# Layernorm epilogue of a linear-attention plus soft-MoE layer: two token tiles handled as one pair instead of two merged sequences

## What was changed

Tiles of a pair are handled in one list of 14 segments (`epiA_pair_segs`). The statistics tile `st8` is laid out so that the same quantity of both tiles lies in neighbouring columns, and the small operations (mean, scaled square, ln, exp, l2 factor) work on two columns at a time. The negated variance is made by two VectorE `tensor_tensor` operations on two columns instead of one `scalar_tensor_tensor` for each tile. The wide VectorE multiplications and additions work on both tiles at once, with the 1024-element weight rows repeated by a broadcast access pattern. The wide ScalarE operations stay one for each tile. The copy of a tile out of PSUM waits for that tile's matmuls alone (`peo_tile`). The positions at which the list is cut between the stages, and the table classes, are set anew.

```diff
+            peo_tile[tile64] = peO.n
...
-                W(raw, "sc", peO)
+                W(raw, "sc", peO, peo_tile[t64a])
...
+                sc.activation(out=stp(MEAN), in_=stp(S1), func=AF.Identity,
                               scale=-INV_C)
...
-                v.scalar_tensor_tensor(out=st(par, NVAR), in0=st(par, MEAN),
-                                       scalar=st(par, MEAN), in1=st(par, S2C),
-                                       op0=ALU.mult, op1=ALU.subtract)
+                v.tensor_tensor(out=stp(10), in0=stp(MEAN), in1=stp(MEAN), op=ALU.mult)
+                v.tensor_tensor(out=stp(NVAR), in0=stp(10), in1=stp(S2C), op=ALU.subtract)
...
+            lnw_bc = lnw_b[:, :].unsqueeze(1).broadcast_to([128, 2, C])
...
-                v.tensor_tensor(out=tA[:, par, :], in0=tB[:, par, :], in1=lnw_b[:, :], op=ALU.mult)
-                v.tensor_tensor(out=tB[:, par, :], in0=tA[:, par, :], in1=lnb_b[:, :], op=ALU.add)
-                v.tensor_tensor(out=tA[:, par, :], in0=tB[:, par, :], in1=x_tm[:, ti, :], op=ALU.add)
-                v.reduce_sum(out=st(par, S1), in_=tA[:, par, :], axis=AX.X)
+                v.tensor_tensor(out=tA[:, :, :], in0=tB[:, :, :], in1=lnw_bc, op=ALU.mult)
+                v.tensor_tensor(out=tB[:, :, :], in0=tA[:, :, :], in1=lnb_bc, op=ALU.add)
+                v.tensor_tensor(out=tA[:, :, :], in0=tB[:, :, :],
+                                in1=x_tm[:, t0:t0 + 2, :], op=ALU.add)
+                v.reduce_sum(out=st(0, S1), in_=tA[:, 0, :], axis=AX.X)
+                v.reduce_sum(out=st(1, S1), in_=tA[:, 1, :], axis=AX.X)
...
-        CCLS = ["N", "N", "N", "N", "L", "L", "N", "N", "N", "N", "N", "N",
-                "L", "L", "N", "N", "N", "N", "L", "L", "N", "N", "L", "L"]
+        CCLS = ["N", "N", "N", "L", "N", "N", "N", "L", "N", "N", "N", "L", "N", "L"]
```

The segments of the new list are 0 and 1 copies out of PSUM, 2 variance, 3 rstd and first scaling (`f_a1`), 4 weight, bias, residual (`f_e34`), 5 statistics, 6 variance, 7 second norm (`f_a2`), 8 and 9 stores, 10 variance, 11 third norm (`f_a3`), 12 gamma and beta (`f_e9`), 13 l2 factor (`f_a4`). The main loop:

```diff
-            crun(c01, 2, 4)
+            crun(c01, 2, 3)
             EMIT("G", lambda: emit_stage(b + 1, 0))
-            crun(c01, 4, 8)
+            crun(c01, 3, 5)
             EMIT("N", lambda: emit_stage(b + 1, 1, 0))
-            crun(c01, 8, 12)
+            crun(c01, 5, 7)
             EMIT("N", lambda: emit_stage(b + 1, 1, 1))
-            crun(c01, 12, 18)
+            crun(c01, 7, 9)
             EMIT("G", lambda: emit_stage(b + 1, 2, 0))
-            crun(c01, 18, 20)
+            crun(c01, 9, 11)
             EMIT("G", lambda: emit_stage(b + 1, 2, 1))
-            crun(c01, 20, 22)
+            crun(c01, 11, 12)
             EMIT("N", lambda: emit_stage(b + 1, 3, 0))
-            crun(c01, 22, 24)
+            crun(c01, 12, 14)
             EMIT("L", lambda: emit_ffn(0))
             EMIT("L", lambda: emit_ffn(1))
-            crun(c23, 0, 4)
+            crun(c23, 0, 3)
             EMIT("N", lambda: emit_stage(b + 1, 3, 1))
-            crun(c23, 4, 6)
+            crun(c23, 3, 5)
             EMIT("G", lambda: emit_stage(b + 1, 4, 0))
-            crun(c23, 6, 10)
+            crun(c23, 5, 7)
             EMIT("G", lambda: emit_stage(b + 1, 4, 1))
-            crun(c23, 10, 14)
+            crun(c23, 7, 9)
             EMIT("N", lambda: emit_stage(b + 1, 5, 0))
...
```

More of the change, by code:

```diff
@@ L522, in build_nc @@
     v_kevac = {}
+    peo_tile = {}
     def emit_kT(bb):
@@ L619, in st, with stp @@
         def st(par, col):
-            return st8[:, par * 16 + col: par * 16 + col + 1]
+            return st8[:, col * 2 + par: col * 2 + par + 1]
+        def stp(col):
+            return st8[:, col * 2: col * 2 + 2]
         def emit_stats2(par):
@@ L667, in _, with epiA_pair_segs, f_e1a @@
                 peO.inc(mm)
-        def epiA_segs(ti, b=b):
+            peo_tile[tile64] = peO.n
+        def epiA_pair_segs(t0, b=b):
             segs = []
[L671 to L675, removed]
-                W(raw, "sc", peO)
+            ta, tb_ = t0, t0 + 1
+            t64a, t64b = b * NT + ta, b * NT + tb_
+            def f_e1a(sc, raw):
+                W(raw, "sc", peO, peo_tile[t64a])
@@ L677, in f_e1 @@
                 W(raw, "sc", P, p_muu)
                 W(raw, "sc", peF, pef_prologue)
[L679 to L684, removed]
+                W(raw, "sc", V, v_epiA_end.get(t64a - 2))
@@ new lines, in f_e1a, with s_e1a, f_e1b @@
+                sc.activation(out=tA[:, 0, :], in_=pOa[:, :], func=AF.Copy,
+                              accum_out=st(0, S1))
+                sc.activation(out=jb[:, :], in_=pOa[:, :], func=AF.Square,
+                              accum_out=st(0, S2))
+            def s_e1a():
+                scalar_section(f_e1a)
+                a_tile_release[t64a] = A.n
+            segs.append(s_e1a)
+            def f_e1b(sc, raw):
+                W(raw, "sc", peO, peo_tile[t64b])
+                W(raw, "sc", V, v_epiA_end.get(t64b - 2))
+                sc.activation(out=tA[:, 1, :], in_=pOb[:, :], func=AF.Copy,
+                              accum_out=st(1, S1))
+                sc.activation(out=jb[:, :], in_=pOb[:, :], func=AF.Square,
+                              accum_out=st(1, S2))
+                sc.activation(out=stp(MEAN), in_=stp(S1), func=AF.Identity,
@@ L685, in f_e1 @@
                               scale=-INV_C)
-                sc.activation(out=st(par, S2C), in_=st(par, S2), func=AF.Identity,
+                sc.activation(out=stp(S2C), in_=stp(S2), func=AF.Identity,
                               scale=INV_C)
[L688 to L693, removed]
-                W(raw, "v", A)
-                v.scalar_tensor_tensor(out=st(par, NVAR), in0=st(par, MEAN),
-                                       scalar=st(par, MEAN), in1=st(par, S2C),
-                                       op0=ALU.mult, op1=ALU.subtract)
@@ L698, in epiA_segs, with s_e1b, f_nv1 @@
-            segs.append(lambda f=f_nv1: vector_section(f))
-            def f_a1(sc, raw, par=par, ti=ti):
+            def s_e1b():
+                scalar_section(f_e1b)
+                a_tile_release[t64b] = A.n
+            segs.append(s_e1b)
+            def f_nv1(v, raw):
+                W(raw, "v", A)
+                v.tensor_tensor(out=stp(10), in0=stp(MEAN), in1=stp(MEAN), op=ALU.mult)
+                v.tensor_tensor(out=stp(NVAR), in0=stp(10), in1=stp(S2C), op=ALU.subtract)
+            segs.append(lambda: vector_section(f_nv1))
@@ L701, in f_a1 @@
+            def f_a1(sc, raw):
                 W(raw, "sc", V)
-                sc.activation(out=st(par, RSTD), in_=st(par, NVAR),
+                sc.activation(out=stp(RSTD), in_=stp(NVAR),
                               func=AF.Ln, scale=-1.0, bias=eps_c[:, 0:1])
[L704 to L712, removed]
+                sc.activation(out=stp(RSTD), in_=stp(RSTD), func=AF.Exp, scale=-0.5)
+                sc.activation(out=st(0, NMR), in_=st(0, MEAN), func=AF.Identity,
+                              scale=st(0, RSTD))
+                sc.activation(out=st(1, NMR), in_=st(1, MEAN), func=AF.Identity,
+                              scale=st(1, RSTD))
@@ new lines, in f_a1 @@
+                sc.activation(out=tB[:, 0, :], in_=tA[:, 0, :], func=AF.Identity,
+                              scale=st(0, RSTD), bias=st(0, NMR))
+                sc.activation(out=tB[:, 1, :], in_=tA[:, 1, :], func=AF.Identity,
+                              scale=st(1, RSTD), bias=st(1, NMR))
+            segs.append(lambda: scalar_section(f_a1))
+            lnw_bc = lnw_b[:, :].unsqueeze(1).broadcast_to([128, 2, C])
+            lnb_bc = lnb_b[:, :].unsqueeze(1).broadcast_to([128, 2, C])
@@ L713, in f_e34 @@
+            g3_bc = g3_b[:, :].unsqueeze(1).broadcast_to([128, 2, C])
+            b3_bc = b3_b[:, :].unsqueeze(1).broadcast_to([128, 2, C])
+            def f_e34(v, raw):
                 W(raw, "v", A)
@@ new lines, in f_e34, with f_e5 @@
+                v.tensor_tensor(out=tB[:, :, :], in0=tA[:, :, :], in1=lnb_bc, op=ALU.add)
[3 more added lines that the diff above has]
+                v.reduce_sum(out=st(1, S1), in_=tA[:, 1, :], axis=AX.X)
+            segs.append(lambda: vector_section(f_e34))
+            def f_e5(sc, raw):
+                W(raw, "sc", V)
+                sc.activation(out=jb[:, :], in_=tA[:, 0, :], func=AF.Square,
+                              accum_out=st(0, S2))
+                sc.activation(out=jb[:, :], in_=tA[:, 1, :], func=AF.Square,
+                              accum_out=st(1, S2))
+                sc.activation(out=stp(MEAN), in_=stp(S1), func=AF.Identity,
@@ L727, in f_e5, with f_nv2 @@
                               scale=-INV_C)
-                sc.activation(out=st(par, S2C), in_=st(par, S2), func=AF.Identity,
+                sc.activation(out=stp(S2C), in_=stp(S2), func=AF.Identity,
                               scale=INV_C)
-            segs.append(lambda f=f_e5: scalar_section(f))
-            def f_nv2(v, raw, par=par):
+            segs.append(lambda: scalar_section(f_e5))
+            def f_nv2(v, raw):
                 W(raw, "v", A)
-                v.scalar_tensor_tensor(out=st(par, NVAR), in0=st(par, MEAN),
```

(111 more changed lines are left out.)

13 lines of the change are left out of this document (4 added, 9 removed).

## The program it belongs to

```python
def _layernorm(x, gamma, beta):                 # also without gamma and beta
    mu = x.mean(axis=-1, keepdims=True)
    var = ((x - mu) ** 2).mean(axis=-1, keepdims=True)
    return (x - mu) * jax.lax.rsqrt(var + LN_EPS) * gamma + beta

# attention part
q = _mlp(x, W1q, b1q, W2q, b2q)                 # gelu(x@W1+b1)@W2+b2, k and v alike
scores = jnp.einsum('bid,bjd->bij', q, k) / scale * tril
out = _layernorm(jnp.einsum('bij,bjd->bid', scores, v), ln_w, ln_b)
x = _layernorm(x + out)                         # x'
# soft-MoE part
xn = _layernorm(x, ln_gamma, ln_beta)
logits = jnp.einsum('bnd,des->bnes', _l2norm(xn) * scale, mu_unit)
dispatch = softmax(logits, axis=1); combine = softmax(logits over all slots)
slot_in = jnp.einsum('bnd,bnes->besd', xn, dispatch)
h = gelu(slot_in @ w1 + b1); slot_out = h @ w2 + b2
x = _layernorm(x + jnp.einsum('besd,bnes->bnd', slot_out, combine))
```

## Where the time went without the edit

| quantity | value |
|---|---|
| time, median of 3 runs | 6112.59 us (5992.62 to 6197.79) |
| time of the profiled execution | 5935.81 us |
| its span, slowest core (fastest core) | 5934.2 us (5906.4 us) |
| granted TensorE clock of that core | 0.749 |
| TensorE matmul busy | 3064.7 us (52%), 11945 instructions |
| ScalarE busy | 1840.7 us (31%), 3566 instructions |
| VectorE busy | 1344.4 us (23%), 2022 instructions |
| ScalarE table loads | 123, 157.8 us |
| chain that ended last, by engine | TensorE 40%, VectorE 18%, ScalarE 17%, issue 11% |
| of it, one-column statistics (tile st) | ScalarE 5%, VectorE 4% |

### Profiler output for the unedited kernel

One profiled execution on the slowest core, in us unless ns is written; L12 is line 12 of the kernel. 1 busy time (PEld: TensorE's weight loads), 2 busy tenths in 40 slices (PEclk: granted clock), 3 DMA queues, 4 the chain that ended last, 5 costly groups with the idle time before them and its releaser, 6 DMA issues.

```text
span 5934.2 us, 40197 instructions; the slowest of 8 cores (5906.4 to 5934.2 us)
## 1 busy us (share of the span) xinstructions
PE 3064.7 (52%) x11945; PEld 1210.3 (20%) x11945; DVE 1344.4 (23%) x2022; ACT 1840.7 (31%) x3566; POOL 173.3 (3%) x299
## 2 busy tenths in 40 slices
PE   0007656565666656565656565657565652522111
PEld 0003222222222222222222222222222221100000
DVE  0000231313222222231312222222213133023333
ACT  0002424242424242424242433333333333122222
POOL 1000000000000000000000000000000000000000
PEclk9999878777777777787777787778787775555555
DMA  9994121211111121111121111121212100322222
GB/s 110 111 116 127 47 62 48 61 61 47 61 47 61 47 76 47 61 47 66 43 79 44 65 47 61 47 74 48 61 47 62 47 26 9 117 72 75 75 75 76
DMA packets 228023, 379.68 MB, mean 64 GB/s; under 512 B 78786, under 2 KB 96210, under 8 KB 226402
## 3 DMA queue, kind: packets, MB, share of 16 engines
q1 hardware_dynamic: 210738, 287.39, 15.3%
q0 software_dynamic: 17072, 89.71, 9.4%
HBM read 352.46 MB, written 101.19 MB: 76 GB/s over the span
## 4 chain that ended last, share of the span: by engine, by line
PE 40%; DVE 18%; ACT 17%; issue 11%; another core or an unknown queue 5%; DMA 3%; SPq 3%; DVEq 1%; ACTq 1%; POOL 1%; POOLq 0%
PE pSA L450 9%; PE pSB L450 7%; ACT st L71 5%; DVE st L71 4%; ACT jb L71 3%; DMA exp_in<-expb 3%; DVE slot_in L71 3%; DVE tA L71 3%; PE pAT L555 3%; PE pOa L665 2%; SPq L391 2%; DVE tB L71 2%; PE pSB L602 2%; PE pSA L602 2%
## 5 line engine op out<-in xcount | busy, mean ns | idle before, releaser
L450 PE MATMUL pSA<-x_fm,wbufA 128*128 128x512 bf16 x1536 | 450.0, 446 | 645.9 <-ACT hbuf L71 469.1
L450 PE MATMUL pSA<-hbuf,wbufB 128*128 128x512 bf16 x1024 | 313.9, 462 | 169.2 <-ACT q_fm L71 137.6
L450 PE MATMUL pSB<-x_fm,wbufA 128*128 128x512 bf16 x1536 | 385.3, 396 | 0.0
L450 PEld LDWEIGHTS pSA<-x_fm,wbufA 128*128 128x128 bf16 x1536 | 163.2, 109 | 891.6 <-issue 763.0
L71 DVE SCALAR_TENSOR_TENSOR st<-st 128x1 f32<-128x1 f32 x256 | 56.2, 219 | 1074.5 <-ACT st L71 640.4
L1217 PE MATMUL pTR<-identS,exp_in 128*128 128x128 bf16 x128 | 23.8, 289 | 533.7 <-DMA exp_in<-expb 533.7
L450 PE MATMUL pSB<-hbuf,wbufB 128*128 128x512 bf16 x1024 | 262.3, 402 | 0.0
L71 ACT ACTIVATE st<-st 128x1 f32<-128x1 f32 (+1 forms) x1024 | 226.5, 221 | 95.0 <-ACT st L71 1.2
L71 DVE TENSOR_TENSOR tA<-tB,lnw_b 128x1024 f32<-128x1024 f32 x64 | 78.4, 1226 | 780.2 <-ACT tB L71 450.8
L555 PE MATMUL pAT<-q_fm,k_fm 128*128 128x512 bf16 x512 | 149.3, 444 | 144.6 <-DVE xn_bf L71 95.0
L450 PEld LDWEIGHTS pSB<-x_fm,wbufA 128*128 128x128 bf16 x1536 | 159.1, 104 | 212.7 <-issue 56.7
(11 more groups left out here) (160 smaller groups left out, 4558.4 us busy)
## 6 DMA issues: line engine op xcount, KB each, us to landing
wbufA<-wb SPq DMA_DIRECT2D x48, 2048.0 KB, 9.4
wbufB<-wb SPq DMA_DIRECT2D x48, 2048.0 KB, 9.4
OUT<-out_sb SPq DMA_DIRECT2D x64, 512.0 KB, 3.4
xb<-x POOLq DMA_DIRECT2D x1, 16384.0 KB, 160.4
x_tm<-xb SPq DMA_DIRECT2D x16, 1024.0 KB, 5.5
xprime<-xp_t POOLq DMA_DIRECT2D x64, 256.0 KB, 2.6
xp_in<-xprime POOLq DMA_DIRECT2D x64, 256.0 KB, 2.8
w1eb<-w1e POOLq DMA_DIRECT2D x1, 8192.0 KB, 87.8
```

Source lines behind the costliest of these rows:

```text
L450: mm = t.matmul(p[:, :], wbuf[:, kc, m * 128:(m + 1) * 128], src[:, kc, :], start=(kc == 0), stop=(kc == NCH - 1))
```

## On the chip

The kernel now needs 5.2% less time.

The changed kernel took 5656.71 us (median of 10 runs, 5654.14 to 5839.96), the kernel before beside it 5998.79 us: a ratio of 0.948, interval 0.943 to 0.952. Run again beside other runs of the kernel before it gave 0.953, interval 0.951 to 0.956.

The account below looks back on a forecast made before the run. It took the bound to be an engine lockstep: TensorE idles while its projection evictions queue on ScalarE behind layernorm segments. Six terms sum to -309 us, 6112.6 to 5804 us; it predicted 5800 us, range 5620 to 5940.

Parts of the forecast that it names:

- Affine work ahead of the v stage: Second pair: affine and residual work emitted ahead of the first v stage starts about 10.5 us earlier in 15 blocks, -158 us.
- Fewer one-column ScalarE operations: Each pair of tiles loses 15 one-column ScalarE operations, 480 in all, together 150 us; 80% counted as on the path, -120 us.
- The copy out of PSUM waits for its own tile: First copy out of PSUM: the third tile's matmuls no longer wait 3.2 us, 16 times, -51 us.
- Two table loads less in a block: First k stage: ln/exp table not loaded between its halves, two loads of 1.283 us less in 15 blocks, -38 us.
- Half as many wide VectorE operations: Wide VectorE operations: ten gaps less a block, each counted at 0.1 us, -17 us.
- The rival, that an operand repeated by a broadcast would halve the rate: Wide VectorE operations take twice two narrow ones: 392 us in all, time about 6195 us; given little chance.
- Gamma and beta steps uncovered in the first pair: First pair: steps directly before their consumer, no longer covered by a stage, 5 us in 15 blocks, +75 us.

## Afterwards

### Why the prediction was right, and where its terms were off

The forecast was 5800 us, and faster with a chance of 0.87, from six terms that add up to -309 us. The two measured ratios, 0.948 and 0.953, are -314 and -277 us of the kernel before beside them. On cores that were not held at a lower clock it is 5900 to 5638 us, -262. The direction and the mechanism were right. The closeness of the sum is in part luck, as the terms below show. So is the forecast time: it starts from 6112.59 us, while ten runs of the kernel before gave 5998.79 and the profiled execution from which the terms were read 5935.81. From the last the same sum gives 5627 us, against 5656.71 measured.

**The main cause is a shorter lockstep between ScalarE and VectorE, for which TensorE waits.** TensorE's wait for ScalarE's evictions into the hidden activations fell from 500.6 to 250.2 us; its matmul work fell only from 3041.0 to 3034.9 us, compared on cores of nearly the same clock (0.755 and 0.756). Half of the gain is one moved cut: with the second pair's affine and residual work emitted ahead of the first v stage, and nothing else changed, the kernel took 0.976 of before, 143 us less. The other half is the handling of two tiles as a pair: with it and the old cuts the kernel took 141 us less. The other new cuts gave nothing more with the old operations: with all new cuts and the old operations the kernel took 86 us less (105 on cores not held back, where the one cut gave 134).

*Affine work ahead of the v stage, said to give 158 us.* Right in mechanism, a little too large: 143 us alone (129 to 157), 134 on cores not held back. The prediction counted the delay from the first tile's scaling, 10.5 us; but the work waits for the scaling of both tiles, and the second ended at 2473.25 + 1.24 = 2474.49 us, so VectorE, which started at 2482.95, was 8.5 us late. Fifteen times that is 127 us, and with this cut moved alone TensorE's wait for the hidden activations fell by 124.0 us. In the changed kernel VectorE starts 0.17 us after the second scaling. The table load and the evictions of the v stage that used to precede the affine work now run beside it.

*Fewer one-column ScalarE operations, said to give 120 us of 150.* Right in kind, too large: this is the term that was mis-sized. Splitting the two-column operations again cost the changed kernel 89 us by the ratios (63 to 115), and only 40 to 51 us on cores not held at a lower clock. The operations themselves cost 156 us, as priced. TensorE's waits grew by 89.1 us, 57% of it and not 80%; and in the same trace, on a core with a clock near that of the changed kernel, TensorE's matmuls took 33 us less, so that the span grew by 43 us. The share on the path was guessed, not read, and that TensorE's own time could move against the waits was no part of the reckoning.

*The copy out of PSUM waits for its own tile, said to give 51 us.* The wait of the third tile's matmuls, 51.5 us in every kernel without it, is absent in every kernel with it. What this wait alone does to the time was not tried.

*Two table loads less in a block, said to give 38 us.* The loads fell from 123 to 93 at 1283 ns, 38.5 us of ScalarE. They came together with other positions of the first pair's segments, and the part of the time that is theirs stays open. One place is seen: a load that stood directly ahead of the l2 square moved to an earlier place, and TensorE's wait for the l2 factor was 17.8 us shorter for it (118.6 with the pair operations and the old cuts, 100.8 with gamma and beta covered). In the kernel before, ScalarE ends its scaling at 2474.49 us, loads the table from 2474.51 and evicts from 2475.80, so a load costs its path 1.3 us. The Trainium skill, "ScalarE: Activation LUTs", section "What ACT_TABLE_LOAD costs", puts a drain of about 1380 ns beside the 1283 ns of the load. This trace shows the 1283 ns and no such drain, and the measurement decides here.

*Half as many wide VectorE operations, said to give 17 us.* Too small as a cost: besides the 160 gaps of 0.1 us (16 us), each wide operation saves 158 ns (2 x 1225 - 2292), 25 us over 160 of them. What reaches the time was not tried alone. (1225 and 2292 differ by 1067 ns for 1024 elements more, so 158 ns of each operation do not depend on its length.) The Trainium skill, "VectorE: DVE Perf Modes", section on the TRN2 errata, gives (N + 151)/0.96 ns for such an addition of N elements in 32 bits; an estimate by it is 1224 and 2291 ns, and the trace agrees. The rival, that an operand repeated by a broadcast would halve the rate, fell with the 2292 ns.

*Gamma and beta steps uncovered in the first pair, said to cost 75 us.* Right: putting these steps back ahead of the second k stage made the changed kernel 66 us faster (49 to 83; 80 on cores not held back) and cut TensorE's wait for the l2 factor from 174.8 to 100.8 us.

The three terms that were tried, on cores not held back, give 134 + 51 - 80 = 105 of the 262 us, each difference to the changed kernel good to some 10 us. An estimate from these is thus 157 us for the rest (table loads, the third tile's wait, wide operations and what no term held), for which the prediction had 106 us. Two terms together about 90 us too large (120 for 51, 158 for 134) were made up in part by others about 50 us too small; the split of those 157 us is open.

Two effects that no term held partly cancel. The pairing releases the first tile's slot part only with the second tile's factor, 16.5 us more wait with the old cuts. And TensorE's time moved between groups of matmuls. The transposed scores ran at the lower clock for longer, 42 us more (149.3 to 191.1). Those into pOa took 32 us less (157.7 to 140.4 and 95.6 to 80.5). Those of the projections into pSA took 46 us less and into pSB 19 us more, read against a core of the kernel before with a clock of 0.755 (448.0 to 416.5 and 310.6 to 295.7; 378.7 to 385.1 and 249.2 to 262.2).

### What to carry to other kernels

Where engines run in program order and a segment waits for everything emitted before it, look in the trace for an operation whose inputs were ready long before it started; moving its emission ahead of the stage between them can be worth as much as rewriting the operations. Check the same list of cuts for the opposite: a step that stands directly before its consumer gives its full length to the path (5 us a block here). And price a removed small operation by the share of it that a waiting engine sees, counted place by place: here 57% of it reached the waits, and by cores of like clock only a quarter to a third reached the time (40 to 51 us). Compare cores at like clocks before reading such a share: the time of the slowest core said 89 us where cores not held back said 40 to 51.

### What the runs showed of the hardware

After a stretch of sparse work that was slightly shorter than before, TensorE stayed at the lower of its two levels for three groups of the score matmuls instead of one. The windows of the two kernels, transposes of k first, scores second (stretch, us, busy of each engine, granted clock, DMA share, GB/s); the kernel before:

```profile
2248.70:2262.10 13.40, 4.05 (x32) 3.10 (x32) 7.67 (x8) 0.00 (x0) 0.00 (x0) 0.50 0.15 56
2262.10:2274.40 12.30, 9.21 (x33) 3.35 (x34) 2.08 (x3) 0.00 (x0) 0.00 (x0) 0.85 0.01 1
```

The changed kernel:

```profile
2134.20:2147.10 12.90, 4.04 (x32) 3.10 (x33) 7.35 (x6) 0.00 (x0) 0.00 (x0) 0.50 0.40 137
2147.10:2162.70 15.60, 12.53 (x33) 4.00 (x34) 2.08 (x3) 0.00 (x0) 0.00 (x0) 0.60 0.00 1
```

Both come from 0.50, 1.2 GHz. In the chain of the changed kernel the four groups of eight matmuls read (start us, us):

```profile
2147.13 3.58 PE pAT L556 x8
2151.71 3.59 PE pAT L556 x8
2156.30 3.58 PE pAT L556 x8
2160.87 1.90 PE pAT L556 x8
```

Before it was one group of 3.58 us and three of 1.90 us, 2.4 GHz. Other blocks of the changed kernel show two or three slow groups, those of before one in every block looked at, and over the run these matmuls took 191.1 us against 149.3. The pair operations with the old cuts took 168.0 us for them, and the changed kernel with its statistics split again 161.9 (core 5); the matmuls are the same 11945 in all of these kernels, so what the other engines do changes how many of them run at the lower clock, by tens of us. They started at nearly the same distance from the last dense work, so what sets the moment at which the clock rises was not found; the mean clock of the whole run did not fall (0.756 against 0.754, medians of a die).
